# Four second-softmax slots in the last superchunk, value products spread later, and SP's first loads held for the value weights

## The chip, the cores and the metric

The kernel runs on all 8 cores of one Trainium2 chip. Each core takes one of the 8 sequences of the input and works alone; nothing is exchanged. The metric is the device time of the slowest core in microseconds (us), the median of several runs. The engines of a core are TensorE (PE, matrix products), VectorE (DVE), ScalarE (ACT), GpSimd (POOL), and SyncE (SP), which only issues DMA transfers here. POOL issues DMA transfers too, through a queue of its own.

## The reference

For every sequence x of 8192 tokens by 1024 features:

```
xn  = layernorm(x)
q,k,v = xn @ wq.T + bq, xn @ wk.T + bk, xn @ wv.T + bv      # 16 heads of 64
# chunks of 128 tokens, C = 64 of them
a_intra = softmax(q k.T / 8) inside a chunk                 # the first softmax
k_means, v_means = means of k and v over each chunk
a_inter = softmax(q k_means.T / 8), chunks j <= c only      # the second softmax
attn = a_intra v + a_inter v_means
ffn  = gelu(xn @ U1 @ V1 + b1) @ U2 @ V2 + b2               # rank 256, width 4096
out  = x + attn @ wo.T + bo + ffn
```

## The kernel before

The 8192 tokens are worked through in 16 superchunks of 512 tokens (i = 0 to 15), each of four chunks. A half-chunk n = 8 i + s (s = 0 to 7) is one chunk with 8 of the 16 heads; n runs from 0 to 127, and `last` = 120 is the first of the last superchunk. All weights stay in SBUF as bf16; POOL's DMA queue casts them from f32 while loading.

Each engine runs a program written out by hand, in order, with semaphores between them. PSUM has eight banks of 512 f32 columns; `bank_table` (L36) walks through PE's order and gives each product its bank, and a product waits until what stood in its bank has been read. Most products take the next bank of a ring; scores, transposes ("tr") and value products ("av") have banks of their own. An order changed on PE is therefore changed in `bank_table` too.

The steps by name:

- `hidden` (h, L782) and `second_rank` (L795) are the feed-forward part, 32 tiles, of which ACT takes the gelu (L1268). `project_out(i, cc, half)` (L715, L722), called o(i, cc, half) here, adds the attention and the feed-forward product of one tile of 128 tokens; DVE's `o_out` (L1108) adds it to the residual tile.
- A half-chunk's softmax goes through `scores` (PE, L656, two banks), `maxima` (DVE, L1048), `exponentials` (ACT, L1301), `inverse` (DVE, L1084), and POOL's first product in `normalise` (L536). The second softmax goes through `scores2` (s2, PE, L673), `shift2` (DVE, L1058 and L1063: maximum and subtraction), `exponentials2` (exp2, ACT, L1312), `inverse2` (DVE, L1092 and L1094), and POOL's second product (L541). `e2_of(n)` is the f32 buffer in which the second softmax is shifted and exponentiated.
- The normalised probabilities have to be transposed. `blocks(n)` on DVE (L982, L984) transposes 32 by 32 blocks; SP's `turn` then writes them to a DRAM scratch (L424) and reads them back rearranged by four loads (L432). For the last four half-chunks PE's `turn_end` (L760) transposes through PSUM instead, and `turn_out` (DVE L1071 or ACT L1291) copies the result out.
- `av(n)` (PE, L691 and L698) multiplies the transposed probabilities by values and value means; `av_out` (DVE L1099 or ACT L1318) evicts it. `value_means` (vm, PE, L641) and `vm_add` (DVE, L1041 and L1042) bring the means of the superchunk into the table vm_bd; vm and av share one bank (AVB). `k_sums` and `k_table` (DVE, L1021 to L1030) do the same for the means of k, which `scores2` needs.

**The start.** SP loads the first four tiles of x, then waits for the first half of wk (L455) and issues bob, b2, the tiles x8 and x9 and the first residual tile. POOL's queue carries, in this order, U1, V1 and U2, wq, the tiles x4 to x7, wk, wv, V2 and wo. PE begins with the feed-forward part of superchunk 0 and goes on with its q, k and v. ACT's `inverse_std(1)` (L1325) needs the statistics of x4 to x7 and stands between the evictions of k's second and third group.

**The middle.** For i = 0 to 14 `attention(i)` interleaves the half-chunks of superchunk i with the q, k and v of superchunk i + 1, and `ffn(i)` stands between.

**The end.** The last superchunk has no next one to interleave with. `finale` runs the first four half-chunks with what is left of superchunk 14 around them, then the feed-forward part with the value products av(n) to av(n + 3) behind its tiles 3, 8, 13 and 18 (`END_AV`) and the scores of half-chunk n + 4 behind tiles 24 and 26, then the last four half-chunks and the output. There the buffers of the probabilities have four slots (in wv, wq and wk, whose weights are done with), `e2_of` has two, and the small tables negm, z1, rz1, negm2, z2 and rz2 have two slots of eight columns. The order on DVE is the list at L1197 to L1260.

## Time and profile before

| | us |
|---|---|
| median of 3 runs (1680.44 to 1726.22) | 1685.08 |
| the profiled run | 1682.4 |
| its span, slowest core (core 5; the others 1674.1 to 1679.2) | 1681.0 |
| PE busy in the span | 1632.5 (97%) |
| DVE, ACT, POOL busy | 1047.2, 1098.8, 478.5 |

The span runs from the first to the last instruction of the slowest core. Busy time says how long an engine had an instruction in work, so a row of a timeline shows its start, its length, what ran, and in brackets how long the engine had been idle before and what ended that. Lengths of neighbouring instructions overlap a little; the distance from one start to the next is what an instruction costs its engine. DMA queue rows give packets, MB written and the share of the 16 DMA engines' time.

### The profile page before, as it was taken

How to read it: one execution, taken by the hardware profiler on the slowest of the kernel's cores; microseconds unless marked ns; L12 is line 12 of the kernel's file. 1: busy time of each engine (PE TensorE's matmuls, PEld its weight loads, DVE VectorE, ACT ScalarE, POOL GpSimd, SP SyncE). 2: the span in 40 equal slices, each digit the busy share in tenths (PEclk: the TensorE clock that was granted, in tenths of full speed). 3: DMA queues.
4: the chain of work that ended last, by engine and by line, in shares of the span. 5: the costliest groups of instructions: out<-in, count | busy, mean ns of one | idle time of the engine just before them, and what ended most of it. 6: DMA issues, size and time to landing. Idle time of an engine off the chain costs nothing.

```text
span 1681.0 us, 34950 instructions; the slowest of 8 cores (1674.1 to 1681.0 us)
## 1 busy us (share of the span) xinstructions
PE 1632.5 (97%) x10032; PEld 774.1 (46%) x10032; DVE 1047.2 (62%) x1794; ACT 1098.8 (65%) x3265; POOL 478.5 (28%) x346
## 2 busy tenths in 40 slices
PE   6999999999999999999999999999999999999887
PEld 3444444444444444444444444444444444444433
DVE  3267465665756667475665757668475785856854
ACT  5436576766767666575766767667576775757665
POOL 3014041321414223051322414223051331413442
PEclk9999999999999999999999999999999999999989
DMA  9974636445573645646455573645646455562451
GB/s 169 193 171 146 178 110 186 119 145 148 142 196 95 176 125 146 174 119 181 122 147 146 140 193 96 187 112 145 174 111 182 117 147 148 135 189 83 124 150 51
DMA packets 133334, 244.61 MB, mean 146 GB/s; under 512 B 17568, under 2 KB 81056, under 8 KB 130336
## 3 DMA queue, kind: packets, MB, share of 16 engines
q1 hardware_dynamic: 129984, 226.65, 48.5%
q0 software_dynamic: 3168, 15.73, 5.5%
q8 instruction: 90, 1.47, 0.4%
q14 instruction: 92, 0.75, 0.2%
HBM read 158.95 MB, written 96.99 MB: 152 GB/s over the span
## 4 chain that ended last, share of the span: by engine, by line
PE 84%; DMA 5%; ACT 4%; DVE 3%; issue 3%; POOL 1%; SPq 0%; another core or an unknown queue 0%; DVEq 0%; ACTq 0%; POOLq 0%
PE B L612 21%; PE B L715 13%; PE B L782 13%; PE B L795 12%; PE B L624 10%; PE B L722 3%; DMA wk<-L_attn_wk 3%; PE B L698 3%; PE B L656 2%; ACT Ex L1301 2%; PE B L586 2%; PE B L691 2%; DVE negm L1048 1%; PE B L673 1%; DMA AT<-scr 1%
## 5 line engine op out<-in xcount | busy, mean ns | idle before, releaser
L536 POOL TENSOR_TENSOR Ex<-Ex,rz 128x1024 bf16<-128x1024 bf16 x124 | 235.0, 1896 | 922.6 <-DVE rz L1084 922.6
L1268 ACT ACTIVATE H_rot<-B,small 128x512 bf16<-128x512 f32 x512 | 348.2, 687 | 212.5 <-PE B L782 211.8
L1301 ACT ACTIVATE Ex<-B,negm 128x128 bf16<-128x128 f32 x992 | 352.8, 383 | 77.5 <-DVE negm L1048 77.3
L782 PE MATMUL B<-P_fm,V 128*128 128x512 bf16 x1024 | 299.9, 380 | 2.5 <-DVE out_st L1108 1.2
L795 PE MATMUL B<-H_rot,U 128*128 128x512 bf16 x1024 | 296.7, 379 | 0.0
L715 PE MATMUL B<-wo,attn 128*128 128x512 bf16 x1008 | 241.8, 383 | 4.7 <-DVE attn L1099 3.3
L1108 DVE TENSOR_TENSOR out_st<-B,out_st 128x512 f32<-128x512 f32 x126 | 86.9, 690 | 244.4 <-PE B L722 244.4
L624 PE MATMUL B<-wv,xn_fm 128*128 128x512 bf16 x960 | 226.8, 379 | 0.0
L612 PE MATMUL B<-xn_fm,wq 128*128 128x512 bf16 x960 | 219.3, 379 | 2.2 <-ACT q_fm L1275 1.8
L1301 ACT ACTIVATION_READ_ACCUMULATOR Ex<-B,negm 128x1 f32 x992 | 220.2, 222 | 0.0
L612 PE MATMUL B<-xn_fm,wk 128*128 128x512 bf16 x960 | 216.9, 379 | 0.0
L553 POOL TENSOR_TENSOR out_st<-out_st,bob 128x1024 f32<-128x1024 f32 x63 | 148.0, 2349 | 226.2 <-DMA out_st<-L_attn_hidden_states 224.9
L1048 DVE TENSOR_REDUCE negm<-B 128x4 f32<-128x512 f32 x256 | 164.4, 684 | 39.2 <-PE B L656 33.0
L715 PEld LDWEIGHTS B<-wo,attn 128*128 128x128 bf16 x1008 | 97.9, 98 | 126.6 <-issue 14.5
L795 PEld LDWEIGHTS B<-H_rot,U 128*128 128x128 bf16 x1024 | 100.2, 98 | 120.8
L1318 ACT ACTIVATE attn<-B 128x512 bf16<-128x512 f32 x93 | 55.5, 597 | 149.3 <-PE B L698 149.1
L982 DVE STREAM_TRANSPOSE TT<-Ex 128x1024 bf16<-128x1024 bf16 x120 | 148.2, 1235 | 3.3 <-POOL Ex L536 3.1
L782 PEld LDWEIGHTS B<-P_fm,V 128*128 128x128 bf16 x1024 | 94.9, 98 | 119.3 <-issue 9.9
L624 PEld LDWEIGHTS B<-wv,xn_fm 128*128 128x128 bf16 x960 | 93.9, 98 | 113.3
L612 PEld LDWEIGHTS B<-xn_fm,wq 128*128 128x128 bf16 x960 | 89.8, 97 | 102.8 <-issue 3.5
L612 PEld LDWEIGHTS B<-xn_fm,wk 128*128 128x128 bf16 x960 | 89.9, 98 | 99.2
L1275 ACT ACTIVATE q_fm<-B,bq_eff 128x512 bf16<-128x512 f32 x128 | 89.8, 701 | 67.1 <-PE B L612 67.1
(125 smaller groups left out, 1736.5 us busy)
## 6 DMA issues: line engine op xcount, KB each, us to landing
scr<-TT SPq DMA_DIRECT2D x120, 384.0 KB, 2.7
AT<-scr SPq DMA_DIRECT2D x480, 96.0 KB, 2.5
out_st<-L_attn_hidden_states SPq DMA_DIRECT2D x63, 512.0 KB, 5.7
out<-out_st SPq DMA_DIRECT2D x63, 512.0 KB, 3.9
x_ring<-L_attn_hidden_states SPq DMA_DIRECT2D x224, 128.0 KB, 5.6
scr_x<-xn_bl SPq DMA_DIRECT2D x14, 1024.0 KB, 7.5
xn_fm<-scr_x SPq DMA_DIRECT2D x56, 256.0 KB, 5.6
U<-L_ffn_U POOLq DMA_DIRECT2D x5, 512.0 KB, 18.7
```

The source lines that it names most:

```text
L536: gp.tensor_tensor(e, e, rz1[:, 8 * (n % 2):8 * (n % 2) + 8].unsqueeze(2) .to_broadcast([128, 8, 128]), ALU.mult).then_inc(p_norm, 1)
L553: gp.tensor_tensor(st_tile(u), st_tile(u), bob2[:], ALU.add).then_inc(p_res, 1)
L612: mm = pe.matmul(out[:], w[:, (fc * 8 + ec) * 128:(fc * 8 + ec + 1) * 128], xn_cols(i, ec), start=(ec == 0), stop=(ec == 7))
L624: mm = pe.matmul(out[:], xn_of(i)[:, st * 1024 + ec * 128:st * 1024 + ec * 128 + 128], wv[:, (half * 8 + ec) * 512:(half * 8 + ec + 1) * 512],
L715: pe.matmul(out[:], at[:, ec * 128:(ec + 1) * 128], wo[:, (half * 8 + ec) * 512:(half * 8 + ec + 1) * 512], start=(ec == 0), stop=False)
L782: mm = pe.matmul(out[:], V1[:, (g * 2 + rc) * 128:(g * 2 + rc + 1) * 128], P_fm[:, rc * 512:(rc + 1) * 512], start=(rc == 0), stop=(rc == 1))
L795: mm = pe.matmul(B[bank[key][0]][:], U2[:, g * 256 + rc * 128:g * 256 + rc * 128 + 128], h_of(g), start=(g == 0), stop=(g == 31), skip_gro ...
L982: ve.transpose(out[:, 0:8], e[:, 0:8])
L1048: ve.reduce_max(negm[:, 8 * (n % 2) + 4 * r:8 * (n % 2) + 4 * r + 4], B[bank[("s", n, r)][0]][:].rearrange("p (a b) -> p a b", a=4), axis= ...
L1268: ac.activation(h_of(g), B[b][:], AF.Gelu_apprx_tanh, bias=b1_f[:, g:g + 1]).then_inc(read[b], 1)
L1275: ac.activation(q_fm[i % 2][:, j * 512:(j + 1) * 512], B[b][:], AF.Identity, bias=bq_eff[:, j:j + 1], scale=0.125).then_inc(read[b], 1)
L1301: ex = ac.activation(ex_of(n)[:, (4 * r + p) * 128:(4 * r + p + 1) * 128], B[b][:, p * 128:(p + 1) * 128], AF.Exp, bias=negm[:, o + p:o + ...
```

## The change

- *Second softmax, last superchunk:* `e2_of` gets four slots, two of them in wk, and the small tables get four (`small_of`); DVE now shifts all four half-chunks before the first is normalised; the waits in `shift2`, `inverse` and `inverse2` follow. DVE's list is rewritten accordingly: the second scores of s0 to s3 go together, the two score products s0 and s1 go ahead of o(14,2,0), one value product is evicted by ACT instead of DVE, and `vm_add` stands behind the four `blocks`. A quarter of `k_sums` moves into the half-chunk before.
- *Feed-forward part:* the value means move into it, behind tile 4; the value products go to tiles 10, 15, 20 and 25, and the scores of s4 to tiles 28 and 29.
- *Tail:* the order of scores, output products and transposes is changed, transposes of s6 and s7 take the score banks, and ACT takes part 0 of the transposes of s4 as well.
- *SP at the end:* the load of the residual tile 61 moves from among the turns of s0 to s3 behind them, and the store of tile 59 ahead of them.
- *Start:* POOL's queue carries x4, x5, wk's first half, x6, x7, wk's second half. SP waits for wv's second half instead of wk's first, and issues x8, x9, bob, b2 and the residual in that order. The sum of bob and b2 on DVE moves from between the value evictions to half-chunk 2.

```diff
-END_AV = (3, 8, 13, 18)
-END_S, END_S2 = 24, 26
+END_AV = (10, 15, 20, 25)
+END_VM, END_S, END_S2 = 4, 28, 29
...
-            fill(("tr", n, part))
+            fill(("tr", n, part), S_BANKS[n % 2][part] if n % 4 >= 2 else None)
...
-    negm = sb("negm", [128, 16], F32)
-    z1 = sb("z1", [128, 16], F32)
...
-        if n >= last and n % 2:
-            return wv[:, 4608:5632].bitcast(F32)
-        return E2[:]
+        j = n % 4 if n >= last else 0
+        if j >= 2:
+            return wk[:, 6144 + 1024 * (j - 2):7168 + 1024 * (j - 2)].bitcast(F32)
+        return wv[:, 4608:5632].bitcast(F32) if j else E2[:]
...
+    def small_of(n):
+
+        return slice(8 * (n % 4), 8 * (n % 4) + 8)
...
-            sp.wait_ge(d_wk[0], 16)
-            sp.dma_start(out=bob2[:], in_=bo_h.partition_broadcast(128)).then_inc(d_bob, 16)
-            sp.dma_start(out=b2_tmp, in_=b2_h.partition_broadcast(128)).then_inc(d_bob, 16)
+            sp.wait_ge(d_wv[1], 16)
...
                     load_x(8)
                     load_x(9)
+                    sp.dma_start(out=bob2[:], in_=bo_h.partition_broadcast(128)).then_inc(d_bob, 16)
+                    sp.dma_start(out=b2_tmp, in_=b2_h.partition_broadcast(128)).then_inc(d_bob, 16)
                     load_res(0)
...
             store(4 * nsc - 6)
+            store(4 * nsc - 5)
             turn(last)
-            load_res(4 * nsc - 3)
             turn(last + 1)
-            store(4 * nsc - 5)
             turn(last + 2)
             turn(last + 3)
+            load_res(4 * nsc - 3)
             load_res(4 * nsc - 2)
             store(4 * nsc - 4)
...
-            for dst, src, done in ((wq, wq_h, d_wq), (wk, wk_h, d_wk), (wv, wv_h, d_wv)):
-                for j in range(2):
-                    load(dst, src, 4096 * j, 4096 * j + 4096, done[j])
-                if dst is wq:
-                    for t in range(4, min(8, 4 * nsc)):
-                        gp.wait_ge(v_xn, t - 3)
-                        gp.dma_start(out=x_tile(t),
-                                     in_=x_h[t * 128:(t + 1) * 128, :]).then_inc(d_xp[t - 4], 16)
+            def load_next_x(t):
+                gp.wait_ge(v_xn, t - 3)
+                gp.dma_start(out=x_tile(t),
+                             in_=x_h[t * 128:(t + 1) * 128, :]).then_inc(d_xp[t - 4], 16)
+
+            for j in range(2):
+                load(wq, wq_h, 4096 * j, 4096 * j + 4096, d_wq[j])
+            load_next_x(4)
+            load_next_x(5)
+            load(wk, wk_h, 0, 4096, d_wk[0])
+            load_next_x(6)
+            load_next_x(7)
+            load(wk, wk_h, 4096, 8192, d_wk[1])
+            for j in range(2):
+                load(wv, wv_h, 4096 * j, 4096 * j + 4096, d_wv[j])
...
                 scores(n)
+                scores(n + 1)
                 project_out(i - 1, 2, 0)
-                scores(n + 1)
                 project_out(i - 1, 2, 1)
-                scores2(n)
                 av(n - 2)
                 scores(n + 2)
-                scores2(n + 1)
-                value_means(i)
                 scores(n + 3)
-                scores2(n + 2)
-                scores2(n + 3)
+                for s in range(4):
+                    scores2(n + s)
                 av(n - 1)
                 project_out(i - 1, 3, 0)
                 project_out(i - 1, 3, 1)
...
+                    if g == END_VM:
+                        value_means(i)
                     if g in END_AV:
                         av(n + END_AV.index(g))
...
                 project_out(i, 0, 0)
-                project_out(i, 0, 1)
                 scores(n + 6)
                 scores2(n + 6)
+                project_out(i, 0, 1)
+                scores(n + 7)
+                turn_end(n + 4)
                 project_out(i, 1, 0)
-                turn_end(n + 4)
-                scores(n + 7)
                 scores2(n + 7)
+                av(n + 4)
                 turn_end(n + 5)
-                av(n + 4)
                 project_out(i, 1, 1)
                 turn_end(n + 6)
                 av(n + 5)
                 project_out(i, 2, 0)
+                av(n + 6)
                 turn_end(n + 7)
-                av(n + 6)
                 project_out(i, 2, 1)
...
-                if n > last:
-                    ve.wait_ge(p_a2, n - 1)
-                elif n:
+                if n >= last + 4:
+                    ve.wait_ge(p_a2, n - 3)
+                elif 0 < n <= last:
                     ve.wait_ge(p_a2, n)
...
-                if n >= 2:
-                    ve.wait_ge(p_norm, n - 1)
+                if n >= 4:
+                    ve.wait_ge(p_norm, n - 3)
...
-                    ve.wait_ge(p_a2, n - 1)
+                if n > 3:
+                    ve.wait_ge(p_a2, n - 3)
...
-                if s == 3:
-                    ve.wait_ge(d_bob, 32)
-                    after_own(ve.tensor_tensor(bob2[:], bob2[:], b2_tmp, ALU.add))
...
+                    if i == nsc - 2 and s >= 6:
+                        k_sums(nsc - 1, 4 * (s - 6), 2 * s - 8)
...
                     if n == 2:
+                        ve.wait_ge(d_bob, 32)
+                        after_own(ve.tensor_tensor(bob2[:], bob2[:], b2_tmp, ALU.add))
                         bias_row_out(0)
                         bias_row_out(1)
...
             maxima(n)
-            after_own(k_sums(i, 4, 8))
-            k_table(i)
+            maxima(n + 1)
             blocks(n - 1)
             o_out(i - 1, 2, 0)
-            maxima(n + 1)
-            o_out(i - 1, 2, 1)
-            shift2(n)
-            inverse(n)
             av_out(n - 2)
             maxima(n + 2)
-            shift2(n + 1)
+            after_own(k_sums(i, 6, 8))
+            k_table(i)
+            maxima(n + 3)
+            o_out(i - 1, 2, 1)
+            for s in range(4):
+                shift2(n + s)
+            inverse(n)
             inverse2(n)
+            o_out(i - 1, 3, 0)
+            o_out(i - 1, 3, 1)
+            for s in range(1, 4):
+                inverse(n + s)
+                inverse2(n + s)
+                blocks(n + s - 1)
+            blocks(n + 3)
             vm_add(i)
-            inverse(n + 1)
-            maxima(n + 3)
-            inverse2(n + 1)
-            blocks(n)
-            av_out(n - 1)
-            shift2(n + 2)
-            inverse(n + 2)
-            inverse2(n + 2)
-            blocks(n + 1)
-            shift2(n + 3)
-            o_out(i - 1, 3, 0)
-            inverse(n + 3)
-            inverse2(n + 3)
-            o_out(i - 1, 3, 1)
-            blocks(n + 2)
-            blocks(n + 3)
             for s in range(4):
...
             shift2(n + 5)
             inverse(n + 4)
             inverse2(n + 4)
+            maxima(n + 6)
             o_out(i, 0, 0)
             o_out(i, 0, 1)
-            maxima(n + 6)
+            inverse(n + 5)
             shift2(n + 6)
-            inverse(n + 5)
-            o_out(i, 1, 0)
             inverse2(n + 5)
             maxima(n + 7)
-            turn_out(n + 4, 0)
             turn_out(n + 4, 1)
+            o_out(i, 1, 0)
             shift2(n + 7)
             inverse(n + 6)
             inverse2(n + 6)
+            av_out(n + 4)
             turn_out(n + 5, 1)
-            av_out(n + 4)
             o_out(i, 1, 1)
+            turn_out(n + 6, 1)
+            av_out(n + 5)
             inverse(n + 7)
             inverse2(n + 7)
-            turn_out(n + 6, 1)
             o_out(i, 2, 0)
             turn_out(n + 7, 1)
...
-            both(last)
-            both(last + 1)
+            for n in range(last, last + 4):
+                both(n)
             exponentials2(last)
-            both(last + 2)
-            exponentials2(last + 1)
-            both(last + 3)
-            exponentials2(last + 2)
-            exponentials2(last + 3)
+            av_out(last - 1)
+            for n in range(last + 1, last + 4):
+                exponentials2(n)
             gelu(nsc - 1)
             for n in range(last + 4, last + 8):
                 both(n)
                 exponentials2(n)
-            turn_out(last + 5)
+                if n in (last + 5, last + 6):
+                    turn_out(n - 1)
             turn_out(last + 6)
-            av_out(last + 5)
+            av_out(last + 6)
             turn_out(last + 7)
-            av_out(last + 6)
             av_out(last + 7)
```

(`bank_table` follows PE's order; the other small tables grow like negm.)

## Rows read from the trace of the kernel before

**Rows 1.** Busy us by stretch: PE, PEld, DVE, ACT, POOL; PEclk, DMA share, GB/s

```profile
105.00:1583.00 1478.00, 1470.41 (x9033) 693.25 (x9031) 952.57 (x1636) 998.08 (x3020) 430.62 (x299) 1.00 0.53 145
1596.00:1608.00 12.00, 6.85 (x37) 3.12 (x34) 10.66 (x20) 5.56 (x28) 6.78 (x5) 0.50 0.72 201
```

**Rows 2.** PE's timeline, start: start us, us, instruction, idle before

```profile
68.39 8.84 PE L612 MATMUL B<-q_fm,wk 128*128 128x512 bf16 x40 [1.74 <-DMA wk<-L_attn_wk]
...
93.96 7.07 PE L624 MATMUL B<-wv,q_fm 128*128 128x512 bf16 x32 [2.46 <-DMA wv<-L_attn_wv]
```

**Rows 3.** PE's timeline, last superchunk

```profile
1594.24 1.51 PE L641 MATMUL B<-v_ring,sel 128*64 128x512 bf16 x8 [3.70 <-DVE attn L1099]
...
1603.53 3.57 PE L715 MATMUL B<-wo,attn 128*128 128x512 bf16 x8 [3.27 <-DVE attn L1099]
...
1610.24 1.03 PE L782 MATMUL B<-P_fm,V 128*128 128x512 bf16 x4
1612.49 1.15 PE L782 MATMUL B<-P_fm,V 128*128 128x512 bf16 x4 [1.22 <-DVE out_st L1108]
...
1644.82 0.40 PE L656 MATMUL B<-k_fm,q_fm 64*128 64x128 bf16 x8 [1.32 <-DVE Q_fm L1008]
...
1656.99 1.44 PE L760 MATMUL B<-identity_b,Ex 128*128 128x128 bf16 x12 [2.30 <-DVE wq L1071]
...
1675.50 1.89 PE L748 MATMUL B<-wo,attn 128*128 128x512 bf16 x8 [0.84 <-ACT attn L1318]
```

**Rows 4.** The tile wk: its loads by POOL, their landing

```profile
L512 POOL DMA_DIRECT2D wk<-L_attn_wk x2: 528/529/530, 20.6 to 23.9; - x2
...
DMA to landing us min/median/max: 47.7/49.5/51.3
```

**Rows 5.** POOL's DMA queue, 58.4 to 61.5, 68.3 to 75.2, 84.2 to 93.9 us

```profile
q0 software_dynamic: 233, 0.94, 112.6%
...
q0 software_dynamic: 133, 0.96, 84.0%
...
q0 software_dynamic: 189, 1.13, 76.5%
```

**Rows 6.** DVE's timeline, start

```profile
62.84 0.68 DVE L948 BATCH_NORM_STATS2 bns<-xn_bl 128x6 f32<-128x512 f32 x1
...
122.74 0.69 DVE L1114 SCALAR_TENSOR_TENSOR bob<-B,bob 128x512 f32<-128x512 f32 x1 [0.29 <-PE B L771]
```

**Rows 7.** ACT's timeline, start

```profile
72.81 1.28 ACT L1325 ACT_TABLE_LOAD   x1
```

**Rows 8.** DVE's timeline, last superchunk

```profile
1584.81 2.28 DVE L1021 TENSOR_REDUCE ksum<-k_fm 128x16 f32<-128x2048 bf16 x1
...
1597.95 0.69 DVE L1042 TENSOR_TENSOR vm_bd<-B,vm_bd 64x512 bf16<-64x512 f32 x1
...
1598.91 1.29 DVE L1048 TENSOR_REDUCE negm<-B 128x4 f32<-128x512 f32 x2
1600.12 0.65 DVE L1092 TENSOR_REDUCE z<-wv 128x8 f32<-128x488 f32 x1
...
1600.99 1.23 DVE L982 STREAM_TRANSPOSE wk<-Ex 128x1024 bf16<-128x1024 bf16 x1
...
1602.73 0.65 DVE L1099 CAST attn<-B 128x512 bf16<-128x512 f32 x1
1603.31 0.66 DVE L1058 TENSOR_REDUCE negm<-B 128x8 f32<-128x496 f32 x1
...
1604.73 0.19 DVE L1084 RECIPROCAL rz<-z 128x8 f32<-128x8 f32 x1
```

**Rows 9.** The page's costliest groups: busy us, mean ns | idle before, releaser

```profile
L536 POOL TENSOR_TENSOR Ex<-Ex,rz 128x1024 bf16<-128x1024 bf16 x124 | 235.0, 1896 | 922.6 <-DVE rz L1084 922.6
...
L1301 ACT ACTIVATE Ex<-B,negm 128x128 bf16<-128x128 f32 x992 | 352.8, 383 | 77.5 <-DVE negm L1048 77.3
```

**Rows 10.** SP's timeline of DMA issues, last superchunk

```profile
1605.59 1.74 SPq L432 DMA_DIRECT2D wq<-scr  x4
```

48 lines of the change are left out of this document (23 added, 25 removed).

## The prediction

> **What bounds the kernel now.** I read the busy time by stretches first. Between 105 and 1583 us TensorE (PE) is busy for 1470.4 of 1478.0 us at the full granted clock [rows 1]. Nothing that the change does there can be worth more than a few tenths of a microsecond, and nothing that it saves ahead of that stretch is lost in it: PE hands every microsecond on. So I read only PE's timeline at the two ends, for the waits in brackets. At the start PE waits 1.74 us for the first half of wk and 2.46 us for the second half of wv [rows 2]. In the last superchunk it waits 3.70 us ahead of the value means, 3.27 us ahead of the output product of the chunk before, 1.22 us in the feed-forward part, and later 1.32, 2.30 and 0.84 us [rows 3]. There the granted clock also falls: 0.50 from 1596 to 1608 us [rows 1], where eight 512-column matmuls take 3.57 us [rows 3] instead of 1.73 (40 of them take 8.84 us at the full clock, 0.216 each [rows 2]). VectorE (DVE) is busy for 10.66 of those 12 us [rows 1]: it paces that stage. So the change can win the start's waits and part of the end, and no more.
>
> I write s0 to s7 for the last eight half-chunks (n = 120 to 127) and T0 for the moment at which PE ends the last feed-forward matmul, before 1644.82 - 1.32 = 1643.50 us [rows 3]. Times at the end are given as if the start had not moved.
>
> **Start: the order on POOL's queue.** wk's halves landed at 20.6 + 47.7 = 68.3 and 23.9 + 51.3 = 75.2 us [rows 4]. The first now goes ahead of x6 and x7, two loads of 0.52 MB. Loads of that kind moved 0.94 MB in 3.1 us [rows 5], so 3.5 us: wk's first half lands at 64.8, PE is there at 68.39 - 1.74 = 66.65, and the 1.74 us go. What is late next: x6 and x7, at 68.3. Their statistics (two passes of 0.68 us for each tile [rows 6]) end near 70.0, and ACT comes to its L1325 at 72.81 - 1.74 = 71.1 [rows 7], so they still fit, with 1 us to spare. wk's second half has the same bytes ahead of it as before, so it lands at 75.2 at the latest; bob and b2 are out of its way, and at POOL's share of 84.0% [rows 5] the 6.9 us between the halves become 5.8, so 74.1. PE is there four groups of 1.73 us after 66.65, at 73.6: a new wait between 0.5 and 1.6 us. I take the middle, 1.1, which leaves 0.6 of the 1.74.
>
> **Start: SP's loads held.** SP now waits for wv's second half instead of wk's first, so 2.6 MB (x8, x9, bob, b2, the first residual) no longer share the engines with wv. POOL's queue had 76.5% of the last 9.7 us [rows 5]; alone the half takes 7.4. Two halves behind 74.1 to 75.2 land by 90.0 at the latest; PE, which came at 93.96 - 2.46 = 91.5, now comes at 90.9: the 2.46 us go. Queued behind SP's wait are only these loads and the first turns of the probabilities. SP's 2.6 MB begin at 90 us beside 2.6 MB that POOL still has. POOL's rate of 1.13 MB in 9.7 us [rows 5] ends them at 112; SP's queue moves 0.064 MB/us beside it (the other fifth), 1.4 MB, and the other 1.2 MB at 0.30 MB/us end at 116. The sum of bob and b2 on DVE is now needed just ahead of the row at 122.74 [rows 6], 119 after the shift. So it is hidden, by 3 us, and costs one microsecond for each that it comes after 119. The start gives 0.6 + 2.5 = 3.1 us; bounds 4.2 (no new wait) and 1.5 (the margin at L1325 eaten).
>
> **Costed at nothing.** The small tables (negm, z1, rz1 and the like) grow from two slots to four: DVE's reciprocals wait for an older product of POOL. In the middle PE has no wait to lose [rows 1]. The sum of bob and b2 (two of the 0.69 us of [rows 6]) moves on DVE from between the value evictions to a place where DVE waits for the bias row anyhow. On SP the store of tile 59 now stands ahead of the first turn of s0; it waits for DVE's eviction of o(14,3,1), and DVE ends blocks(s0) 2.7 us after that, so it holds nothing up. The load of tile 61 goes behind the last turn; its sum with the bias has until the tail. Transposes s6 and s7 get the score banks, free since their exponentials.
>
> **Last superchunk, up to the feed-forward part.** DVE, with durations of [rows 8] from one start to the next: a pair of maxima 1.2, blocks 1.74, shift2 1.42, inverse2 0.87, an eviction of 512 columns 0.6, vm_add 1.4, k_sums over half of k 2.28. The maxima of s0 began at 1584.81 - 1.2 = 1583.6; a quarter of k_sums (1.15) now stands ahead, so 1584.75. Then maxima s0 and s1 (2.4), blocks (1.75), two evictions (1.2), maxima s2 (1.2), the last quarter and k_table (1.15, and 0.4 as an estimate from two instructions of 0.19), maxima s3 (1.2), an eviction (0.6): 1594.65. Four shift2 in one run: 1600.35; the first inverse and inverse2: 1601.3. ACT: the exponentials of s1 need the buffer that blocks leaves at 1588.9; eight activations of 0.35 us (352.8 us by 992 [rows 9]) are 2.8 for a half-chunk, three of them end at 1597.3, then exp2(s0) and the eviction of the value product, which the change moved to ACT: 1598.5. PE's o(14,3,0) starts there, before at 1603.53 [rows 3].
>
> How long it takes depends on the clock. PE has only 1.5 us of work between 1592 and 1598.5, about as little as it had ahead of the slow stretch of [rows 1]. The Trainium skill, "TensorE: Matmul & The Clock Gate", "Part 1: The HAM clock gate", has it that half speed is the resting state and activity lifts it; that speaks against a change which gathers PE's idle time in one piece. The trace agrees, with its 0.50 behind the 3.70 us. By that rule the first group is slow, as in the sum below; at the full clock throughout the sum would be 2.2 us larger. Two output groups of ten matmuls are 4.3 us at 2.4 GHz and 8.6 at 1.2: the feed-forward part starts at 1602.8 or 1607.1. I take the first group slow and the second fast, 1605.0; before 1610.24, plus the 1.22 us stall behind it.
>
> **Feed-forward part.** Before, 1610.24 to 1643.50 less that stall: 32.0 us, four value products and scores of s4 in it, as after. The value means move in: 1.0 more (an estimate, between the 1.51 of [rows 3], partly at the slow clock, and half of that), 33.0. And a new wait: av(s0) may not start until vm_add has read the bank, and vm_add now stands behind all four blocks. After PE's o(14,3,1), DVE has an eviction 0.6, three inverse pairs 2.9, four blocks 7.0, vm_add 1.4: 11.9 us. (POOL's products, 1.9 [rows 9] and about 1.0 a half-chunk, keep just ahead of the blocks.) PE is at av(s0) after 11 hidden and 8 second-rank pairs of 0.432 and the means, 9.2 us. So 2.7 us of wait. The turn through memory is not later than that: its four loads begin 2.9 us behind blocks(s0) (1602.73 [rows 8] to 1605.59 [rows 10]) and take 1.74 to issue, so 8 us after the group. T0 = 1605.0 + 33.0 + 2.7 = 1640.7, a gain of 2.8 (0.7 and 5.0 by the clock; 2.7 more without the wait).
>
> **Tail.** Before, from T0 to the last eight matmuls 1675.50 - 1643.50 = 32.0 us [rows 3]. After, at 2.4 GHz: the 1.3 us for the two casts stay. PE then has scores s5, o, scores s6, o, scores s7 and the first transposes to T0 + 7.9. The second transposes of s4 go into bank 1, which shift2(s6) frees: DVE is through its list to there (casts, maxima, shift2, inverses, maxima, two evictions, shift2) at T0 + 9.5. That wait of 1.6 takes the place of the 2.30. Behind it 0.5, 0.4, 0.7 and 0.8 us of short waits, work of 16.4 us: the last eight start at T0 + 28.3. Gain 3.7; if the clock falls behind the 1.6 us as it did behind the 2.30 (twelve transposes in 1.44 us [rows 3]), some 1.7 less. I take 2.8.
>
> **Sum.** 3.1 + 2.8 + 2.8 = 8.7 us of the profiled 1681.0 us span: 1672.3. The run took 1.4 us outside the span (1682.4): 1673.7, so 1674. The median shown, 1685.08, is 2.7 us above that run.
>
> **Rivals.**
> - *Clock and bank are kinder* (0.22): no slow group, or DVE ahead of av(s0): 2.2 to 4.9 us more, 1669 to 1672. For it: PE now has 1.5 us of work in a gap where 3.70 us held nothing. Against it: DVE's list behind o(14,3,1) has no idle time to give up.
> - *Little is left* (0.20): x7 late for L1325 (1.6 less), both groups slow (2.1 less), the tail's clock down (0.9 less): 1678. This is also the case in which waits only change place.
> - *vm_add decides* (0.06): a DVE list that runs late delays all four value products and everything behind, one for one. Its place is av(s0); 2.7 us are in the sum; from 11.4 us on, a list of 20.6 us instead of 11.9, the kernel is slower than before, say 1688. It would take POOL's products twice as long as [rows 9].
> - The forecast has 0.52.
>
> **How the numbers follow.** All gains at their upper bounds (4.2, 5.0 + 2.7, 3.7) make 15.6: 1667. All at the lower ones (1.5, 0.7, 2.0) make 4.2: 1678; runs differ by 3 us more. Range 1666 to 1682. Two per cent (34 us), about what a measurement of this kernel can tell from no change, is more than the ends hold to win: faster 0.01; slower 0.02, part of the last rival; the rest within.
>
> **What would show it.** Right: no wait of PE for wk's first half or wv, one near 1 us ahead of k's fifth group; the feed-forward part beginning 5 us sooner; one PE wait of 2 to 3 us at av(s0), released by DVE's vm_bd; a wait near 1.6 us at the transposes of s4, released by shift2. Wrong: waits of PE between 105 and 135 us (late bob, x8 or turns), ACT idle at L1325, no wait at av(s0), or PE waiting for a landing of wq there.

## The result, and the profile after

Over 20 runs each, the changed kernel took 1676.19 us in the median (lowest 1673.32) and the kernel before 1682.74 (lowest 1678.28): ratio 0.9964, 95% interval 0.9954 to 0.9974, a gain of some 6 us. Ratios and means, here and below, leave out slow runs (over 1.5% above the fastest of the same kernel, or with one die at a lower clock), here three of the kernel before and one of the changed. By the bound of two per cent that is no difference, though the interval lies below 1. The forecast was 1674.0 us with a range of 1666 to 1682. As a ratio it was 1673.7 / 1682.4 = 0.9948, a gain of 8.7 us. So about 2.7 us of the expected gain are missing.

I split each core's span at six marks that PE's timeline gives: the first query product of superchunk 1 (97.64 in the rows below), o(14,2,0), o(14,3,0), the feed-forward part's first hidden product, the end of its last second-rank product (T0), and the first of the last eight matmuls. Each entry is the mean over the eight cores of one profiled execution, lowest and highest core in brackets; the last column is the same stretch as the prediction had it, against core 5.

| stretch, us | before | after | gain | predicted gain |
|---|---|---|---|---|
| start to first query product | 100.0 (97.5 to 102.7) | 96.4 (95.2 to 97.6) | 3.6 | 3.1 |
| from there to o(14,2,0) | 1481.4 (1479.7 to 1484.3) | 1482.1 (1478.3 to 1488.2) | -0.7 | 0 |
| o(14,2,0) to o(14,3,0) | 19.6 (19.5 to 19.9) | 15.4 (14.9 to 16.1) | 4.2 | 5.0 |
| o(14,3,0) to the feed-forward part | 6.5 (6.0 to 7.1) | 6.4 (5.4 to 7.1) | 0.1 | 0.2 |
| feed-forward part, to T0 | 33.4 (32.9 to 34.2) | 36.0 (35.5 to 37.5) | -2.6 | -2.4 |
| T0 to the last eight | 31.0 (30.3 to 32.0) | 30.7 (30.0 to 31.7) | 0.4 | 2.8 |

The list of cores shows that the slowest, core 2, is no longer a typical one (the median of its die is 1673.5 us, of the other 1671.8):

```profile
core 2: 1679.5 us, clock 0.996
...
core 5: 1672.3 us, clock 0.996
```

The rows that answer to those of before are read on core 5, the core shown before. PE's timeline at the start: both waits of [rows 2] are gone, and a new one of 1.32 us stands ahead of the fifth group of k.

```profile
66.75 7.07 PE L623 MATMUL B<-q_fm,wk 128*128 128x512 bf16 x32
75.14 1.89 PE L623 MATMUL B<-q_fm,wk 128*128 128x512 bf16 x8 [1.32 <-DMA wk<-L_attn_wk]
...
83.83 13.98 PE L635 MATMUL B<-wv,q_fm 128*128 128x512 bf16 x64
97.64 1.89 PE L623 MATMUL B<-xn_fm,wq 128*128 128x512 bf16 x8
```

PE's timeline of the last superchunk (against [rows 3]): the 3.70 and 3.27 us are gone. In their place stand 2.45, 0.57, 1.37, 0.84, 1.28 and 0.85 us ahead of o(14,3,0), then 1.04 us behind ScalarE's (ACT's) H_rot and 1.54 us behind vm_bd.

```profile
1584.76 0.40 PE L667 MATMUL B<-k_fm,q_fm 64*128 64x128 bf16 x8 [2.45 <-ACT Ex L1302]
1585.72 0.67 PE L684 MATMUL B<-km_bd,q_fm 128*128 128x122 bf16 x8 [0.57 <-DVE km_bd L1040]
1587.76 0.57 PE L684 MATMUL B<-km_bd,q_fm 128*128 128x124 bf16 x4 [1.37 <-DVE out_st L1118]
1589.18 0.57 PE L684 MATMUL B<-km_bd,q_fm 128*128 128x124 bf16 x4 [0.84 <-DVE E L1073]
1591.03 0.59 PE L702 MATMUL B<-AT,vm_bd 128*128 128x128 bf16 x4 [1.28 <-DMA AT<-scr]
1593.03 3.57 PE L726 MATMUL B<-wo,attn 128*128 128x512 bf16 x8 [0.85 <-ACT attn L1319]
...
1597.25 2.05 PE L726 MATMUL B<-wo,attn 128*128 128x512 bf16 x8
...
1602.37 0.59 PE L793 MATMUL B<-P_fm,V 128*128 128x512 bf16 x2 [1.04 <-ACT H_rot L1269]
...
1612.08 0.38 PE L702 MATMUL B<-wq,vm_bd 128*128 128x128 bf16 x4 [1.54 <-DVE vm_bd L1052]
```

ACT's timeline shows that its eviction of the value product ahead of o(14,3,0) waits 1.59 us for PE. It also names the 1.04 us: ACT waits 5.85 us for the first hidden tile, and only then comes the table load of 1.28 us ahead of the first gelu.

```profile
1592.29 0.60 ACT L1319 ACTIVATE attn<-B 128x512 bf16<-128x512 f32 x1 [1.59 <-PE B L709]
...
1593.29 1.11 ACT L1313 ACTIVATE wk<-wk 128x496 f32<-128x496 f32 x2
1600.24 1.28 ACT L1269 ACT_TABLE_LOAD   x1 [5.85 <-PE B L793]
1601.54 3.07 ACT L1269 ACTIVATE H_rot<-B,small 128x512 bf16<-128x512 f32 x5
```

And DVE's timeline names the 1.54 us: vm_add runs behind the last of the four blocks, without a pause ahead of it.

```profile
1609.67 0.67 DVE L994 STREAM_TRANSPOSE wk<-wv 128x512 bf16<-128x512 bf16 x1
1610.26 0.65 DVE L1051 TENSOR_TENSOR vm_bd<-B,vm_bd 64x512 bf16<-64x512 f32 x1
1610.92 0.69 DVE L1052 TENSOR_TENSOR vm_bd<-B,vm_bd 64x512 bf16<-64x512 f32 x1
```

PE's timeline of the tail: the 1.32 us of [rows 3] is still there (1.33), 1.54 us stand where 2.30 stood, and o(15,1,0) behind them takes 3.30 us for its eight matmuls on this core (1.89 on cores 2, 3 and 4, whose waits are the same; three of the eight cores have the long one).

```profile
1636.35 0.40 PE L667 MATMUL B<-k_fm,q_fm 64*128 64x128 bf16 x8 [1.33 <-DVE Q_fm L1018]
...
1644.70 0.38 PE L771 MATMUL B<-identity_b,Ex 128*128 128x128 bf16 x4 [1.54 <-DVE wk L1073]
1645.04 3.30 PE L726 MATMUL B<-wo,attn 128*128 128x512 bf16 x8
...
1651.52 1.89 PE L726 MATMUL B<-wo,attn 128*128 128x512 bf16 x8 [0.91 <-DVE wk L1073]
...
1656.89 1.89 PE L726 MATMUL B<-wo,attn 128*128 128x512 bf16 x8 [0.95 <-DVE attn L1109]
...
1666.71 1.89 PE L759 MATMUL B<-wo,attn 128*128 128x512 bf16 x8 [0.84 <-ACT attn L1319]
```

The middle is where the cores part. The groups by line, from 100 to 1575 us, for the value products on core 2 and then on core 5 (the last part is idle time ahead of the group, by releaser):

```profile
L702 PE MATMUL B<-AT,vm_bd 128*128 128x128 bf16 x468 | 45.2, 219 | 9.5 <-DMA AT<-scr 8.8 <-issue 0.4 <-DVE E L1073 0.3
...
L702 PE MATMUL B<-AT,vm_bd 128*128 128x128 bf16 x468 | 45.2, 219 | 2.0 <-DMA AT<-scr 1.7 <-issue 0.2
```

On core 2 PE waits 8.8 us in all until transposed probability tables have landed, on core 5 1.7 us. These 7.1 us are about the 7.2 us between their spans; the other stretches differ by about 2 us and less, either way, and nearly cancel. In the kernel before the same waits were 4.4 us on core 5 and 0.9 to 5.3 us over the cores. Such waits also make the feed-forward part longer on cores 2 and 3 (37.5 and 37.2 us): they wait 1.01 and 0.85 us more, for the table of the third value product.

### The profile page after: what moved, and what is told of

The parts are those of the page before. It is cut to its first block, busy times and chain, and to the rows that moved or that the text cites. A ratio compares the mean times of both kernels' runs of the same rounds, so it can differ in the third digit from the quotient of the medians.

```text
span 1679.5 us, 34946 instructions; the slowest of 8 cores (1667.8 to 1679.5 us)
## 1 busy us (share of the span) xinstructions
PE 1629.9 (97%) x10032; PEld 771.5 (46%) x10032; DVE 1047.7 (62%) x1794; ACT 1099.9 (65%) x3266; POOL 479.7 (29%) x346
## 4 chain that ended last, share of the span: by engine, by line
PE 85%; DMA 4%; ACT 4%; issue 3%; DVE 3%; SPq 1%; DVEq 0%; POOL 0%; another core or an unknown queue 0%; ACTq 0%; POOLq 0%
PE B L623 22%; PE B L793 13%; PE B L726 13%; PE B L806 13%; PE B L635 10%; PE B L733 3%; PE B L709 3%; PE B L667 2%; ACT Ex L1302 2%; PE B L702 2%; PE B L597 2%; DMA AT<-scr 1%; PE B L684 1%; DVE negm L1058 1%; SPq L436 1%
## 5 line engine op out<-in xcount | busy, mean ns | idle before, releaser
L1302 ACT ACTIVATE Ex<-B,negm 128x128 bf16<-128x128 f32 x992 | 352.9, 381 | 75.2 <-DVE negm L1058 74.4
L1058 DVE TENSOR_REDUCE negm<-B 128x4 f32<-128x512 f32 x256 | 164.3, 684 | 41.3 <-PE B L667 35.5
```

Of the source, the lines that this page charges most:

```text
L1058: ve.reduce_max(negm[:, 8 * (n % 4) + 4 * r:8 * (n % 4) + 4 * r + 4], B[bank[("s", n, r)][0]][:].rearrange("p (a b) -> p a b", a=4), axis= ...
L1302: ex = ac.activation(ex_of(n)[:, (4 * r + p) * 128:(4 * r + p + 1) * 128], B[b][:, p * 128:(p + 1) * 128], AF.Exp, bias=negm[:, o + p:o + ...
```

## The experiments

Each kernel ran beside the kernel before on the same chip, on three chips in all; the kernel before took 1679.1 to 1680.0 us in these comparisons. I give the ratio and, beside it, the mean of all eight cores' spans over a kernel's runs, less that of the kernel before in the same comparison. PE's marks are again means over the cores of one profiled execution.

| kernel | ratio, 95% interval | mean core, us |
|---|---|---|
| start alone | 0.9987 (0.9977 to 0.9998) | -2.1 |
| hold alone | 0.9987 (0.9976 to 0.9997) | -1.6 |
| POOL's order alone | 1.0001 (0.9989 to 1.0013) | +0.5 |
| end alone | 0.9977 (0.9967 to 0.9987) | -3.9 |
| change with the old tail | 0.9974 (0.9963 to 0.9985) | -5.5 |
| change, early table load | 0.9964 (0.9954 to 0.9975) | -4.4 |
| change, early value means | 0.9955 (0.9940 to 0.9971) | -8.3 |
| change, both | 0.9965 (0.9950 to 0.9980) | -7.7 |
| both, front filled | 0.9953 (0.9936 to 0.9971) | -7.1 |
| both, filled, value products later | 0.9954 (0.9936 to 0.9971) | -9.4 |
| the same, tail filled too | 0.9949 (0.9935 to 0.9964) | -9.6 |

**1. The start alone.**

```diff
-            sp.wait_ge(d_wk[0], 16)
-            sp.dma_start(out=bob2[:], in_=bo_h.partition_broadcast(128)).then_inc(d_bob, 16)
-            sp.dma_start(out=b2_tmp, in_=b2_h.partition_broadcast(128)).then_inc(d_bob, 16)
+            sp.wait_ge(d_wv[1], 16)
...
                     load_x(9)
+                    sp.dma_start(out=bob2[:], in_=bo_h.partition_broadcast(128)).then_inc(d_bob, 16)
+                    sp.dma_start(out=b2_tmp, in_=b2_h.partition_broadcast(128)).then_inc(d_bob, 16)
                     load_res(0)
...
+            load(wk, wk_h, 0, 4096, d_wk[0])
+            load_next_x(6)
+            load_next_x(7)
+            load(wk, wk_h, 4096, 8192, d_wk[1])
...
```

(Not shown: the old queue order, taken out, and the sum of bob and b2 on DVE, which moves to half-chunk 2 as in the change.)

> The kernel before with the two edits of the start alone: POOL's queue takes x tiles 6 and 7 behind the first half of wk, and SP's loads of bo, b2 and the first x tiles wait for the value weights. The end is that of the kernel before. Theory A (start and end add up, and the middle has nothing to do with either): the first query-key matmul of superchunk 1 starts 3 to 4 us earlier than in the kernel before (mean over the cores 100.0 there, 96.4 in the changed kernel), TensorE has no wait left for the value weights, the stretches from the last superchunk's o(14,2,0) on are as before within 0.3 us, and the time falls by 3.0 to 3.8 us, ratio 0.9977 to 0.9983. Theory B (the held loads come back as later landings of scattered attention tables in the middle, which TensorE waits for): the middle, first query-key matmul to o(14,2,0), is longer by 2 us or more on most cores, and the time falls by less than 2 us, ratio 0.999 to 1.000. Theory C (the end carries the whole gain, and the start is worth nothing): the first query-key matmul is earlier but the end keeps its time, ratio 0.9995 to 1.0005.

Measured: the first query product at 95.2 us on the mean, and 97.2 in the run of the end alone, which keeps the old start: 2.0 us, less than the 3 to 4 expected. No core waits for wv. The stretches at the end are those of before within 0.2 us, and the middle is 1481.2 us. Ratio 0.9987. So the start adds up as in theory A, at two thirds of the size. B falls by the middle, which did not grow, and C by the mean core, 2.1 us shorter; the ratio alone, with an interval up to 0.9998, doesn't shut either out. The 3.6 us of the first table were one execution against one.

**2. and 3. Its two parts, each alone.**

> The kernel before with one edit of the start alone: SP holds bo, b2 and the first x tiles until the value weights are in; POOL's queue keeps its order. Theory A (the hold is what frees the weights' transfers, as the prediction has it): TensorE's wait for wv at its first value product falls to under 0.3 us on every core while the wait for wk's first half stays at 1 to 2.5 us, the first query-key matmul of superchunk 1 is 1.0 to 1.5 us earlier on the mean than with the start of before (97.2 with the changed end on this chip), and the ratio is 0.9990 to 0.9995. Theory G (POOL's order does the whole): first query-key matmul and wv waits as before, ratio 0.9998 to 1.0005.

Measured: first query product at 95.6 us, no wait for wv on any core, and the wait for wk's first half left on two cores only. PE's timeline of the one with the longer wait:

```profile
65.05 8.79 PE L612 MATMUL B<-q_fm,wk 128*128 128x512 bf16 x40 [1.13 <-DMA wk<-L_attn_wk]
```

> The kernel before with the other edit of the start alone: in POOL's queue x tiles 6 and 7 go behind the first half of wk instead of ahead of it. Theory A: the wait for wk's first half falls from 1.3 us on the mean to under 0.3, a part of it comes back at wk's second half, the waits for wv stay, and the first query-key matmul is 0.3 to 0.9 us earlier, ratio 0.9994 to 1.0. Theory G (POOL's order does the whole gain of the start, 1.9 us at the first query-key matmul between the kernels run so far): first query-key matmul 1.5 us earlier or more, ratio 0.9985 to 0.9991.

Measured: first query product at 97.4 us, as with the old start. No core waits for wk's first half, six wait for its second half, and the waits for wv stay. PE's timeline of core 7:

```profile
73.65 1.89 PE L619 MATMUL B<-q_fm,wk 128*128 128x512 bf16 x8 [1.55 <-DMA wk<-L_attn_wk]
...
91.21 7.07 PE L631 MATMUL B<-wv,q_fm 128*128 128x512 bf16 x32 [1.27 <-DMA wv<-L_attn_wv]
```

What follows: the hold alone gives the start's ratio, 0.9987, and POOL's order nothing that shows, so G falls. The hold's 1.6 us at the first query product (97.2 to 95.6) are more than A allowed it, and the 0.3 to 0.9 us that A gave the order are missing. It also does most of what POOL's order was for: the wait for wk's first half, on all eight cores before, is left on two. That bob and b2 no longer travel beside wk is the likely reason, not shown by itself.

**4. The end alone.** The changed kernel with the two edits of experiment 1 taken back.

> The changed kernel with the start of the kernel before: the four slots, the end's order and the end's transfers are the new ones, POOL's and SP's first loads the old ones. Theory A (start and end add up): the first query-key matmul stands where it stood before (mean 100.0), o(14,2,0) to o(14,3,0) is 15.0 to 16.1 us instead of 19.5, the FFN of the last superchunk takes 35.5 instead of 33.3, the stretch behind it 30.0 to 31.7, and the time falls by 2.0 to 3.0 us, ratio 0.9982 to 0.9988. Theory C (the end carries the whole gain): ratio 0.996 to 0.997. Theory D (the new order of the end gives its gain back wholly, and the start carries the change): ratio 0.9995 to 1.0005.

Measured: o(14,2,0) to o(14,3,0) 15.6 us, feed-forward part 35.5 on every core, tail 30.0 to 31.7. Ratio 0.9977, and 0.9987 x 0.9977 = 0.9964 is the ratio of the whole change. The two halves add up as in theory A, and D falls. By time alone A and C can't be told apart: 0.9977 lies between their ranges, and its interval reaches into both; against C stands the start's own gain of experiment 1. The marks from o(14,2,0) on give about 2 us; whether the rest of the 3.9 is chance in the middle stays open.

**5. The old tail in the changed kernel.**

```diff
                 project_out(i, 0, 0)
+                project_out(i, 0, 1)
                 scores(n + 6)
                 scores2(n + 6)
-                project_out(i, 0, 1)
+                project_out(i, 1, 0)
+                turn_end(n + 4)
                 scores(n + 7)
-                turn_end(n + 4)
-                project_out(i, 1, 0)
                 scores2(n + 7)
...
```

> The changed kernel with the second half of its end undone: behind the last FFN, TensorE, VectorE and ScalarE take the last four half-chunks in the order of the kernel before; front, FFN and start stay those of the changed kernel. Theory A (the tail's new order is worth 0 to 0.7 us, since the 32.0 us that core 5 took for it before held a stretch at the half clock, and the other cores took 30.3 to 30.9): from the last second-rank matmul of the FFN to the first of the last eight matmuls it takes 30.3 to 31.0 us, and the time is that of the changed kernel plus 0 to 0.7 us, ratio to the kernel before 0.9963 to 0.9970. Theory E (the tail's order is worth the 2.8 us that the prediction gave it): 32 to 33 us there, ratio 0.998 or above.

Measured: 30.7 to 30.9 us on five cores and up to 32.1 on the others, mean 31.2, against 30.0 and up to 31.7, mean 30.7, for the new order. The new order is worth 0.5 to 0.7 us here, within theory A's 0 to 0.7; E's 2.8 us fall. A part of it is the clock: even on the five cores o(15,1,1) takes 2.0 to 3.0 us where 1.89 is the full speed. The time (ratio 0.9974) can't tell 0.7 us apart.

**6. to 8. The feed-forward part: the table load, the value means, and both.**

```diff
@@ ACT
                 exponentials2(n)
+            ac.activation(warm[:], eps[:], AF.Gelu_apprx_tanh)
             gelu(nsc - 1)
@@ DVE
                 blocks(n + s - 1)
+                if s == 2:
+                    vm_add(i)
             blocks(n + 3)
-            vm_add(i)
```

> The changed kernel with ScalarE's gelu table loaded ahead of its wait for the first hidden tile, by a gelu of one column behind the last exponentials; VectorE's order stays that of the changed kernel. Theory A (table load and value means are two waits of their own that add up): the 1.03 us wait for H_rot is gone, and the wait for vm_bd at the first av grows from 1.55 us to 2.0 to 2.6, since TensorE comes there a microsecond earlier and VectorE's blocks do not: the FFN takes 35.3 to 35.6 us, as in the changed kernel, and ratio to before 0.9962 to 0.9967. Theory H (they are independent): the FFN takes 34.4 to 34.6 us, ratio 0.9957 to 0.996.

Measured, table load early: the wait for H_rot is gone, and that for vm_bd is 2.75 us. The feed-forward part takes 35.5 us on five cores and 36.8 to 38.4 on three. PE's timeline of core 4:

```profile
1609.45 0.38 PE L702 MATMUL B<-wq,vm_bd 128*128 128x128 bf16 x4 [2.75 <-DVE vm_bd L1052]
```

Theory A holds: the two waits lie one behind the other, and the saved microsecond is only waited elsewhere. The three longer cores wait no longer, but their products behind the 2.75 us run slower: on core 3 the granted clock is 0.50 from 1612 to 1616 us, on core 4 it is 1.00. That loss was not expected.

> The changed kernel with VectorE adding the value means right behind the blocks of the second half-chunk, and the gelu table loaded where the changed kernel loads it. Theory A (the table load and the value means lie one behind the other on the way to the first av, so that only the later of them shows): the 1.03 us wait for H_rot stays, the 1.55 us wait for vm_bd falls to under 0.2, the first av waits at most 0.5 us for its transposed table's landing, the FFN takes 33.9 to 34.5 us, and the ratio to before is 0.9952 to 0.996. Theory K (the value means are not what the first av waits for, the transposed table is): the wait at the first av stays above 1.2 us under the name of the landing, FFN 35.3 us or more, ratio 0.9962 to 0.9968.

Measured, value means early: 33.7 to 35.2 us, mean 34.3. The 1.03 us for H_rot stay, nothing is waited for vm_bd, and a later value product waits for its table's landing on some cores: the second for 0.47 us on core 0, the fourth for 1.31 on core 2. Ratio 0.9955: theory A. PE's timeline of core 0:

```profile
1599.77 0.59 PE L793 MATMUL B<-P_fm,V 128*128 128x512 bf16 x2 [1.03 <-ACT H_rot L1270]
...
1613.39 0.38 PE L702 MATMUL B<-wq,vm_bd 128*128 128x128 bf16 x4 [0.47 <-DMA wq<-scr]
```

> The changed kernel with two edits in the last superchunk: ScalarE loads the gelu table ahead of its wait for the first hidden tile (a gelu of one column into a spare tile, behind the last exponentials), and VectorE adds the value means right behind the blocks of the second half-chunk instead of behind those of the fourth. Theory A (what the FFN lost, 35.5 against 33.3 us, is the table load of 1.28 us and TensorE's wait of 1.55 us for the value means at the first av): TensorE's 1.03 us wait for H_rot and its 1.55 us wait for vm_bd are both gone or under 0.3, the FFN takes 32.9 to 33.4 us, and the time is 2.0 to 2.6 us under that of the changed kernel, ratio to the kernel before 0.9945 to 0.9953. Theory F (the FFN of the end is bound elsewhere, by ScalarE's gelus or VectorE's blocks, and the waits only move): the FFN still takes 35 us or more, or the stretch behind it grows by as much, ratio 0.996 to 0.997.

Measured, both: mean 33.8 us (33.5 to 34.3), neither wait is left, and the tail takes 30.0 us on all eight cores. In their place the first two value products wait up to 0.9 us each for their tables' landing, which is why A's 32.9 to 33.4 us are missed. By these marks theory F falls; the ratio, 0.9965, is nevertheless in F's range and doesn't reach what A asked for, though the mean core came down by 7.7 us. So the place of vm_add is what the feed-forward part paid for, and the table load shows only once vm_add is out of the way, with about 0.4 us.

**9. The front filled with work that nothing reads.** On top of both edits:

```diff
+            def fill_up(out, count):
+                for _ in range(count):
+                    pe.matmul(out[:], wo[:, 0:128], wo[:, 0:512], start=True, stop=True,
+                              skip_group_check=True)
...
                 scores(n + 2)
+                fill_up(free_for(pe, ("av", n - 1)), 10)
                 scores(n + 3)
                 for s in range(4):
                     scores2(n + s)
+                    fill_up(B[AVB], (0, 5, 4, 0)[s])
                 av(n - 1)
+                fill_up(free_for(pe, ("o", i - 1, 3, 0)), 5)
```

> Both edits of the last superchunk's FFN (early gelu table, early value means), and 26 more 128x512 products whose results nothing reads, put by TensorE where it waits between the third half-chunk's scores and o(14,3,0): into the bank of the value products and into that of o(14,3,0) ahead of its own first product. Theory A (o(14,3,0) takes 3.6 us instead of 1.9, and o(14,3,1) 2.6, since TensorE's clock is granted at half after it idled in that stretch): o(14,3,0) and o(14,3,1) take 1.9 us each on all cores, o(14,3,0) to the FFN's first hidden product takes 4.9 us or less instead of 5.6 to 7.0, and the time falls by 1.5 to 2.3 us against the kernel with the two FFN edits alone, ratio to before 0.995 to 0.9956. Theory J (the long products wait for something else, or the clock falls whatever TensorE does there): they keep 3 us or more, ratio 0.9962 to 0.997.

(It is 24 products, not 26.) Measured: o(14,3,0) to the feed-forward part takes 4.3 us on every core instead of 5.6 to 7.0. Busy time by stretches on core 4 (PE, PEld, DVE, ACT, POOL, then the granted clock, the DMA share and GB/s), first of the changed kernel:

```profile
1578.00:1588.00 10.00, 4.88 (x52) 3.14 (x50) 9.54 (x17) 9.42 (x53) 2.34 (x1) 0.68 0.60 186
1588.00:1597.00 9.00, 8.15 (x32) 3.28 (x31) 3.81 (x8) 2.33 (x5) 2.87 (x2) 0.60 0.41 135
```

and of the filled one, with the two rows of PE's timeline that matter:

```profile
1578.00:1588.00 10.00, 8.45 (x63) 4.17 (x65) 9.32 (x16) 9.79 (x49) 2.09 (x1) 1.00 0.63 193
1587.00:1596.00 9.00, 8.80 (x44) 3.66 (x44) 7.06 (x16) 6.12 (x10) 6.02 (x5) 1.00 0.52 177
```

```profile
1587.24 1.89 PE L726 MATMUL B<-wo,attn 128*128 128x512 bf16 x8
...
1603.56 0.58 PE L702 MATMUL B<-wq,vm_bd 128*128 128x128 bf16 x4 [2.24 <-DMA wq<-scr]
```

The granted clock is 1.00, all of it at 2.4 GHz, where it was 0.68 and 0.60, a part at 1.2 GHz, and eight matmuls take 1.89 us instead of 3.57: theory A, J falls. In the first of the two stretches PE is busy for 8.45 of 10 us with the filler and for 4.88 without. That activity lifts the clock from a half-speed resting state is what the Trainium skill states in "TensorE: Matmul & The Clock Gate", "Part 1: The HAM clock gate", and these rows agree. But the 2.1 us were not kept. PE came to the first value product sooner, its table's way through memory did not: PE waits for the landing for 1.6 to 3.0 us there, at the half clock for a while behind it (0.66 from 1603 to 1608 us on core 4), and the feed-forward part grew from 33.8 to 36.2 us on the mean. From o(14,2,0) to the last eight matmuls it is 85.9 us, and 85.8 without the filler.

**10. The value products later, 11. and the tail filled as well.**

```diff
-END_AV = (10, 15, 20, 25)
+END_AV = (13, 18, 23, 27)
```

> The kernel with the early gelu table, the early value means and the 24 filling products of the front, with the four value products of the last FFN set behind groups 13, 18, 23 and 27 instead of 10, 15, 20 and 25. Theory A (there the first av waited 2.2 to 3.0 us for its transposed table, because the front had come earlier and the table's way through memory had not, and that idle time also put TensorE's clock at half for a while): the wait falls under 0.3 us, the FFN takes 33.0 to 33.6 us instead of 34.7 to 37.4, and the time falls by 2 to 3 us more, ratio to before 0.9935 to 0.9945. Theory L (the next table is as late, and the wait only goes to the second av): FFN 34.5 us or more, ratio 0.995 or above.

Measured: the wait at the first value product is gone, but on cores 0, 2 and 6 the last one waits 2.3 us. PE's timeline of core 0:

```profile
1624.89 0.38 PE L702 MATMUL B<-wq,vm_bd 128*128 128x128 bf16 x4 [2.31 <-DMA wq<-scr]
```

On the other five it waits 0.7 to 1.5. The feed-forward part takes 33.4 to 36.6 us, mean 34.8. Ratio 0.9954 where 0.994 was expected: theory L, only that the wait went to the fourth product and not to the second. The four tables go through memory one behind the other on SP's queue: on core 0 the stores start at 1599.96, 1604.23, 1610.70 and 1615.46 us, the last three 0.1 us behind the loads of the table before. On three cores the last is as late as the first was.

```diff
+                fill_up(free_for(pe, ("av", n + 4)), 6)
                 scores(n + 5)
...
+                    if part and n == last + 4:
+                        fill_up(B[AVB], 7)
```

> The same, and 13 more filling products in the last stretch: six ahead of the second half-chunk's scores where TensorE waits 1.3 us for Q_fm, seven ahead of the second transposes of its first half-chunk where it waits 1.5 us. Theory A (the last stretch takes 30.0 us on some cores and 31.7 on others, because after these two waits the clock is granted at half on some): 30.0 us on every core and o(15,1,0) 1.9 us everywhere instead of 3.2 on some, and the time falls by 0.3 to 0.8 us more, ratio to before 0.9930 to 0.994. Theory M (the two lengths of that stretch come from something else): both still occur, and the ratio is that of the run without the 13 products.

Measured: tail 30.0 us on six cores, 31.7 on two. There o(15,1,0) is at 1.89 us now, but o(15,2,0), behind the 0.95 us wait that was not filled, takes 3.23 and 3.40. PE's timeline of core 7:

```profile
1642.33 1.89 PE L726 MATMUL B<-wo,attn 128*128 128x512 bf16 x8
...
1652.53 3.40 PE L726 MATMUL B<-wo,attn 128*128 128x512 bf16 x8 [0.95 <-DVE attn L1120]
```

The granted clock there is 0.53 (1652.5 to 1656 us). So the long tail comes from half the clock behind PE's waits, and with two of them filled it stands behind a third. Neither theory fits whole: o(15,1,0) is short on every core, as in A, but both lengths still occur, as in M. Nor does two cores of eight show that the filler helps: over the executions with the unfilled new order it is none (experiment 8) to five. That it would vanish with all of the waits filled was not tried. Ratio 0.9949, the lowest of all, though its interval reaches over those of experiments 7 to 10.

## Why the prediction was right, and where it was not

The range, 16 us wide, reaches to within a microsecond of the kernel before, so the time says little; the parts say more.

**Start: within its bounds, wrong in its parts.** Forecast 3.1 us, found 3.6 in the first pair of executions and 2.0 in experiments 1 and 4. "bob and b2 hidden" held. Of the split, 0.6 for POOL's order and 2.5 for the hold, the first is nothing: the order moved the wait from wk's first half to its second, all of it. Where the new wait of 0.5 to 1.6 us was forecast, the eight cores have 0 to 1.96, 0.9 on the mean.

**The middle: the overlooked part.** "Nothing that the change does there can be worth more than a few tenths" took 7.6 us of idle time for filler. On core 5 alone 4.4 of it were waits for tables' landings, and these are drawn anew in each execution: core 2 spanned 1679.5, 1668.3 and 1670.3 us in the first three runs of the changed kernel, and the waits of one core lie between 0.5 and 8.8 us in all the kernels read, with the old start and the new. So nothing shows that the change caused them: the mean of the middle lies between 1478.6 and 1482.1 us over all these kernels, old start or new. But the time is that of the slowest of eight cores. Beside the last experiment's kernel, whose slowest core stands 4.4 us above its mean core, the kernel before stands 3.7 above; beside that of experiment 9, 2.5, it stands 4.3 above. So a gain on the mean core can come out smaller or larger in the time, and these runs show no rule for it.

**Front: right in size, 0.8 us too good, on another path.** o(14,3,0) was to come 5.0 us sooner and came 4.2 sooner. The prediction ended its sum with ACT's exponentials and the eviction of the value product. But ACT waits for PE there, 1.59 us on core 5 and 0.35 to 0.61 on cores 0, 1 and 6: the value product stands in PE's order behind the last second scores, which wait 0.84 us for DVE's first shift2. The wait for the landing of its table comes on top on four cores (1.28 us on core 5, 0.3 to 0.4 on the others). One group slow and one fast, 6.5 us, was 6.4.

**Feed-forward part: right in sum, and by the right mechanism.** Forecast 33.0 + 2.7 = 35.7 us, found 35.5 at the full clock. The row shows a wait of 1.54 us at av(s0) and not 2.7, because I had let the stall of 1.22 us go with its releaser. Behind it stood the gelu table load, which needs the first hidden tile, and 1.04 us of it stayed. With the load taken out, the wait measured 2.75 us. My list of DVE's work was right to 0.1 us. The 36.0 us of the mean are cores 2 and 3, with their waits for landings.

**Tail: the step that failed.** Forecast gain 2.8 us, found 0.4 (0.3 at the full clock). Both terms were off. The 32.0 us of before were core 5's, the longest of the eight: behind the 2.30 us not only the twelve transposes ran slow, as the prediction had it, but o(15,1,1) too. On core 1 nothing behind the same wait ran slow, and the stretch took 30.3 us. PE's timelines before, core 5 and then core 1:

```profile
1659.35 3.59 PE L715 MATMUL B<-wo,attn 128*128 128x512 bf16 x8
...
1651.73 0.83 PE L760 MATMUL B<-identity_b,Ex 128*128 128x128 bf16 x12 [2.29 <-DVE wq L1071]
...
1653.42 1.89 PE L715 MATMUL B<-wo,attn 128*128 128x512 bf16 x8
```

So a stretch at half the clock on one core was counted as work that a new order could save. The 28.3 us of after are 30.0 at the full clock: the first 9.7 of them as forecast (9.5), but behind it the waits are 3.26 us on core 4 (0.91, 0.39, 0.17, 0.95 and 0.84) and not 2.4, above all those for shift2(s7) and the value product's eviction, and the work is 17.1 and not 16.4.

**The rivals.** The kinder clock and bank did not come by themselves; in experiments 9 and 7 an edit brings each of them. "Little is left" named three losses; of these the tail's clock came, on three of the eight cores. vm_add did not decide, but it cost what was written down for it.

**What is missing.** By the first table the pair of executions gained 5.0 us on the mean core where 8.7 were forecast. Of the 3.7 missing, 2.4 are the tail's, 0.8 the front's, 0.7 the middle's and 0.3 those of the two stretches of the feed-forward part; the start gave 0.5 more. That the sum ends inside the range owes something to luck: the start's 3.6 us are 2.0 in experiments 1 and 4. The medians over 20 runs are kinder, 6 us, which one pair of executions can't tell from 5.0.

## What to carry to other kernels

Take the length of a stretch from all cores, not from the slowest one alone: a stretch of core 5 with half the clock in it looked like 1.7 us to be won. Where a wait is removed, look at what ran under its cover, a table load above all, and at what the next consumer waits for; three times here (POOL's order, the table load, the filled front) a saved wait was waited again within some 15 us. On eight cores the time is that of the unluckiest, so a gain on the mean core need not be the gain in time.

## What the runs showed of the hardware

- A table load stands behind the wait of the first activation that needs it: ACT idled 5.85 us and then loaded for 1.28 us. A gelu of one column ahead of that wait (0.20 us) takes it out of the way. The load's 1.28 us agree with the Trainium skill, "ScalarE: Activation LUTs", "What ACT_TABLE_LOAD costs" (about 1283 ns). The drain of about 1380 ns that this section adds for every switch isn't there: in experiment 6 (core 5) the load starts 0.02 us behind the last exponentials and the gelu 0.02 us behind the load, so by the measurement the switch costs 1.28 us.
- Equal waits leave equal work at different clocks: behind 1.3 and 1.5 us of waits o(15,1,0) took 3.30 us on core 5 of the changed kernel, at a granted clock of 0.55, and 1.89 on core 4, at 1.00. In the 8.6 us ahead PE had been busy for 6.89 us on either.
- Products that nothing reads can lift the clock: 24 of them in PE's idle time bring it from 0.60 to 1.00 and shorten what stands behind them by 2.1 us. In experiment 9 the next wait took it all back; with later value products and the tail filled the marks from o(14,2,0) on come to 83.7 us against 85.8.
